# A state-space and expert block on one core: softplus with tokens on partitions, summed by transposes on TensorE

### Which function is being tuned?

```python
def _mamba_dir(x, inW, convW, convB, xpW, dtW, dtB, Alog, Dp, outW):
    xi, z = jnp.split(jnp.einsum('bld,ed->ble', x, inW), 2, axis=-1)
    u = silu(conv(xi) + convB)
    dt, Bm, Cm = jnp.split(jnp.einsum('bld,ed->ble', u, xpW), [8, 24], axis=-1)
    delta = jax.nn.softplus(jnp.einsum('blr,dr->bld', dt, dtW) + dtB)
    A = -jnp.exp(Alog)
    def step(h, ins):
        d_t, B_t, C_t, u_t = ins
        h = h * jnp.exp(d_t[:, :, None] * A) + (d_t * u_t)[:, :, None] * B_t[:, None, :]
        return (h, jnp.einsum('bdn,bn->bd', h, C_t))
    ...
topk_vals, topk_idx = jax.lax.top_k(tokens @ router_w.T, 2)
weights = jax.nn.softmax(topk_vals, axis=-1)
out = sum over the two picked experts of weight * expert(token)
```

### What does the change do?

Tokens instead of channels are on the partitions from the dt product to Ln. The bias comes in as a ninth row of the weights against a row of ones. The three terms are added on TensorE: 12 accumulating transposes for each half of the channels, then a ScalarE copy from PSUM into delta. The product with u stays on GpSimd; the correction stays on VectorE with its signs turned. Routing has fewer operations. The tables of pieces are new.

```diff
-PE_SIDE: ... 8: "ln2T/0", 10: "hid0a/1 router/0 hid0b/1", 11: "gr0/1 hid1a/0 eo0/1 hid1b/0", 13: "eo1/1 hid2a/1 gr1/1", ...
+PE_SIDE: ... 9: "ln2T/1 hid0a/1 router/0 deB0/0 hid0b/1", 11: "gr0/1", 13: "deB1/1 gr1/0", 14: "hid1a/0 eo0/1 hid1b/0 eo1/1", ... 27: "deF0/1 deF1/0 hid6a/1 ..."
-ACT_SIDE: ... 7: "dtB1 zB0 xn1 spBexp spBadd", ... 11: "spBln mod1", 12: "mod2 raw0a uDB raw0b", 14: "gapexp gr0 gelu0 ...", ...
+ACT_SIDE: ... 9: "zB1 spBexp", 11: "spBadd xn2 mod1", 13: "mod2 spBln raw0a", 14: "uDB raw0b deB0 gr0 deB1 gapexp", ... 29: "deF0", 30: "deF1", ...
-DVE_SIDE = {3: "ln1", 4: "res", 7: "corrB", 11: "routeA", 13: "routeB", 14: "comb0", 15: "comb1", ... 27: "corrF", ...}
-POOL_SIDE = {1: "finish", 8: "root1", 10: "root2", 11: "dB0", 14: "dB1", 15: "dB2", 29: "dF0", 30: "dF1", 31: "dF2"}
+DVE_SIDE = {0: "ln1", 5: "res", 11: "corrB", 12: "routeA", 14: "routeB comb0", 16: "comb1", ... 28: "corrF comb4 comb5", ...}
+POOL_SIDE = {4: "finish", 5: "root1", 8: "root2", 14: "duB", 31: "duF"}
...
             def dt(dst, q, d, k):
                 pe.wait_ge(xdbl_done, q + 1)
-                nc.tensor.matmul(dst, dtw[32:32 + DTR, d, k * P:(k + 1) * P], xdbl[32:32 + DTR, :],
-                                 start=True, stop=True).then_inc(dt_full, 1)
+                for h in range(2):
+                    at = (2 * k + h) * P
+                    last = nc.tensor.matmul(dst[:, h * DI:(h + 1) * DI], xdbl[32:33 + DTR, at:at + P],
+                                            dtwb[32:33 + DTR, d, :], start=True, stop=True)
+                last.then_inc(dt_full, 1)
+
+            def de(dst, q, k):
+                if k == 0:
+                    pe.wait_ge(corr_done, q + 1)
+                    pe.wait_ge(expln_s, 3 * (q + 1))
+                for part in (sp_r, sp_e, sp_l):
+                    for s in range(TT):
+                        last = nc.tensor.matmul(dst[:, s * P:(s + 1) * P], part[:, s, k * P:(k + 1) * P], ident,
+                                                start=(part is sp_r and s == 0), stop=(part is sp_l and s == TT - 1),
+                                                is_transpose=True)
+                last.then_inc(de_full, 1)
...
+            def delta_copy(src, q, d, k):
+                act.wait_ge(de_full, ND * q + k + 1)
+                nc.scalar.copy(delta[:, d, k, :], src).then_inc(delta_done, 1)
...
             def route_b(c):
                 dve.wait_ge(gap_exp, c + 1)
                 nc.vector.tensor_scalar(gate[:, :, 0:1], gap_e[:], 1.0, None, ALU.add)
-                reciprocal, gate * gap_e, two is_equal, pick * gate, pick0 + pick1
+                pick1 * gap_e, reciprocal, pick0 + pick1, times reciprocal (one is_equal moved to route_a)
...
-            def delta_part(q, d, part):
-                if part == 0:
-                    nc.gpsimd.tensor_tensor(sp_r[:], sp_r[:], sp_e[:], ALU.subtract).then_inc(delta_s, 1)
-                elif part == 1:
-                    nc.gpsimd.tensor_tensor(delta[:, d], sp_l[:], sp_r[:], ALU.add).then_inc(delta_s, 1)
-                else:
-                    nc.gpsimd.tensor_tensor(du[:, d], delta[:, d], u[:, d], ALU.mult).then_inc(delta_s, 1)
+            def du_step(q, d):
+                pool.wait_ge(delta_done, ND * (q + 1))
+                nc.gpsimd.tensor_tensor(du[:, d], delta[:, d], u[:, d], ALU.mult).then_inc(du_done, 1)
```

More of the change, by code:

```diff
@@ L32 @@
 MODS = 7
-DPARTS = 3
 EPS = 1e-5
@@ L36 @@
 ROOT = 6
-ROUTE = 2 * TT + 7
+ROUTE = 2 * TT + 6
 XR = 2 * NS + DTR
@@ L57 @@
+ACT_SIDE = {3: "uB0 uB1", 4: "yB0 yB1", 5: "xn1 att xdB", 6: "dtB0", 7: "zB0 dtB1", 9: "zB1 spBexp", 11: "spBadd xn2 mod1", 13: "mod2 spBln raw0a", 14: "uDB raw0b deB0 gr0 deB1 gapexp", 15: "gelu0 gelu1a", 16: "gr1 gelu1b gr2", 19: "raw2a gr3 raw2b yF0 yF1", 21: "uF0 zF0 uF1 zF1", 23: "xdF gelu2 gelu3a gelu3b", 24: "dtF0", 26: "dtF1 spFexp spFadd spFln", 28: "raw4a raw4b gelu4 gelu5a gelu5b", 29: "deF0", 30: "deF1", 31: "raw6a raw6b gelu6 gelu7a gelu7b uDF"}
 DVE_PRE = {1: "gateB", 17: "gateF"}
[L58 removed]
@@ L59 @@
-POOL_SIDE = {1: "finish", 8: "root1", 10: "root2", 11: "dB0", 14: "dB1", 15: "dB2", 29: "dF0", 30: "dF1", 31: "dF2"}
-SP_SIDE = {3: "x1", 5: "x_in", 10: "rowsB", 15: "store", 28: "rowsF"}
+DVE_SIDE = {0: "ln1", 5: "res", 11: "corrB", 12: "routeA", 14: "routeB comb0", 16: "comb1", 24: "comb2", 25: "comb3", 28: "corrF comb4 comb5", 31: "comb6 comb7"}
+POOL_SIDE = {4: "finish", 5: "root1", 8: "root2", 14: "duB", 31: "duF"}
+SP_SIDE = {0: "x_in", 6: "x1", 8: "store", 9: "rowsB", 29: "rowsF"}
 FFN = [f"hid{e}{h}" for e in range(NE) for h in "ab"] + [f"eo{e}" for e in range(NE)]
@@ L65 @@
          + [f"gelu{e}{h}" for e in range(1, NE, 2) for h in "ab"] + [f"comb{e}" for e in range(NE)])
-NEXT = ("ln1T convF0 convF1 zF0 zF1 xdF dtF0 dtF1 xn1 mod1 uF0 uF1 uDF spFexp spFadd spFln ln1 corrF root1 dF0 dF1 dF2 x_in rowsF").split()
+NEXT = ("ln1T convF0 convF1 zF0 zF1 xdF dtF0 dtF1 xn1 mod1 uF0 uF1 uDF spFexp spFadd spFln ln1 corrF root1 deF0 deF1 duF x_in rowsF").split()
 ONCE = ["gr0", "gr1", "gr2", "gr3"]
@@ L101, in emptied @@
     k = int(use[-1])
+    if use.startswith("de"):
+        return "delta_done", ND * q + k + 1
     if use.startswith("conv"):
@@ L147, in build @@
         zeros = sb("zeros", [P, ND * CB])
+        minus_one = sb("minus_one", [P, 1])
+        dtwb = sb("dtwb", [2 * 32, 2, DI])
         held = sb("held", [P, 4])
@@ L164, in build @@
         xdbl = sb("xdbl", [P, CT])
[L165 to L168, removed]
+        sp_e = sb("sp_e", [P, TT, DI])
+        sp_1 = sb("sp_1", [P, TT, DI])
+        sp_l = sb("sp_l", [P, TT, DI])
+        sp_r = sb("sp_r", [P, TT, DI])
         delta = sb("delta", [P, 2, ND, CT])
@@ L197, in build @@
         gap_e = sb("gap_e", [P, TT, 1])
-        gate = sb("gate", [P, TT, 3])
+        gate = sb("gate", [P, TT, 2])
         pick = sb("pick", [P, 2, TT, NE])
@@ L224, in build @@
         uD_done, uD_read = sem("uD_done"), sem("uD_read")
-        expln_s, corr_done, delta_s = sem("expln_s"), sem("corr_done"), sem("delta_s")
+        expln_s, corr_done, delta_done = sem("expln_s"), sem("corr_done"), sem("delta_done")
+        de_full, du_done, dtb_full, dtwb_s, ones_set = (sem("de_full"), sem("du_done"), sem("dtb_full"),
+                                                           sem("dtwb_s"), sem("ones_set"))
         b_loaded = [sem(f"b_loaded{r}") for r in range(RING)]
@@ L242, in build @@
                  "att_done": att_done, "x1_done": x1_done, "h2T_done": h2T_done, "hT_done": hT_done,
-                 "y2_done": y2_done, "xdbl_done": xdbl_done, "u_done": u_done, "sz_done": sz_done, "dt_act": dt_act}
+                 "y2_done": y2_done, "xdbl_done": xdbl_done, "u_done": u_done, "sz_done": sz_done, "dt_act": dt_act,
+                 "delta_done": delta_done}
         block = ctx.enter_context(nc.Block())
@@ L465, in side @@
                         xd(dst, q, d)
+                    elif use.startswith("de"):
+                        de(dst, q, int(use[-1]))
                     elif use.startswith("conv"):
@@ L504, in _ @@
             tap_row(1)
+            for j in range(2 * ND):
+                last = nc.tensor.matmul(yT[:, j // 2, j % 2 * P:(j % 2 + 1) * P],
+                                        field("dtb")[:, j:j + 1].to_broadcast([P, P]), ident, start=True, stop=True,
+                                        is_transpose=True)
+            last.then_inc(dtb_full, 1)
             pe.wait_ge(mods_s, 1)
@@ L514, in _ @@
             zz(bank["0"], 0, 0, 1, 0)
+            pe.wait_ge(dtwb_s, 2)
             dt(bank["1"], 0, 0, 0)
@@ L517, in _ @@
             dt(bank["0"], 0, 0, 1)
+            pe.wait_ge(dt_act, 2 * ND)
+            de(bank["1"], 0, 0)
+            de(bank["0"], 0, 1)
             def last_fills(i, skip):
@@ L523, in _ @@
             pe.wait_ge(wconv_s, 4)
-            iteration(0, {"0": ("dt_act", 2 * ND), "1": ("dt_act", ND)}, AFTER, first=True)
+            iteration(0, {"0": ("delta_done", ND), "1": ("delta_done", 1)}, AFTER, first=True)
             pe.wait_ge(w_late, 16)
@@ L596, in xdbl_copy @@
                 act.wait_ge(xd_full, q + 1)
+                if isinstance(q, int) and q == 0:
+                    act.wait_ge(ones_set, 1)
                 if not (isinstance(q, int) and q == 0):
@@ L603, in dt_acts @@
                 if k == 0 and not (isinstance(q, int) and q == 0):
-                    act.wait_ge(delta_s, DPARTS * (q - 1) + 2)
-                nc.scalar.activation(sp_e[:, k, :], src, ACT.Abs, bias=dtb[:, d, k:k + 1]).then_inc(dt_act, 1)
-                nc.scalar.activation(sp_r[:, k, :], src, ACT.Relu, bias=dtb[:, d, k:k + 1]).then_inc(dt_act, 1)
+                    act.wait_ge(de_full, ND * q)
+                rows = src.rearrange("p (s e) -> p s e", s=2)
+                nc.scalar.activation(sp_e[:, 2 * k:2 * k + 2, :], rows, ACT.Abs).then_inc(dt_act, 1)
+                nc.scalar.activation(sp_r[:, 2 * k:2 * k + 2, :], rows, ACT.Relu).then_inc(dt_act, 1)
```

(51 more changed lines are left out.)

8 lines of the change are left out of this document (1 added, 7 removed).

### Where does the old version spend its time?

The page is one execution under the profiler, slowest core; times in us unless marked ns, Lnnn a source line. Parts: engine busy times, 40 slices in busy tenths (PEclk is TensorE's granted clock), DMA queues, the critical chain, the costliest instruction groups (busy, mean ns, idle before and its releaser), DMA issues.

```text
span 1330.3 us, 15379 instructions
## 1 busy us (share of the span) xinstructions
PE 946.5 (71%) x4380; PEld 646.0 (49%) x4380; DVE 1149.1 (86%) x1208; ACT 869.4 (65%) x1252; POOL 952.3 (72%) x418
## 2 busy tenths in 40 slices
PE   7456647577866877578675777578776787865768
PEld 4244434455544553446444555455544555544546
DVE  2898798989999888998989999898989989999933
ACT  5574737768585875859567685857848596665623
POOL 0886597867897768965878678876778677887510
PEclk9766758789877988789787898878886798868879
DMA  4444433453443524444344434444343342544200
GB/s 162 132 108 115 123 111 105 110 119 112 128 118 100 129 72 142 115 118 126 97 111 111 120 114 125 108 106 113 93 133 109 105 131 72 150 112 127 80 17 8
DMA packets 78441, 145.96 MB, mean 110 GB/s; under 512 B 8880, under 2 KB 8880, under 8 KB 78256
## 3 DMA queue, kind: packets, MB, share of 16 engines
q1 hardware_dynamic: 78384, 145.34, 39.4%
HBM read 142.16 MB, written 3.15 MB: 109 GB/s over the span
## 4 chain that ended last, share of the span: by engine, by line
PE 28%; DVE 27%; issue 21%; ACT 20%; POOL 2%; DVEq 1%; DMA 1%; ACTq 0%; POOLq 0%; SPq 0%
DVE hc L842 12%; DVE state L834 9%; ACT decay L634 6%; PE bank L412 6%; PE yT L378 5%; PE bank L341 5%; PE bank L421 3%; ACT L634 3%; DVE acc L912 2%; POOL drive L1043 2%; PE bank L349 2%; PE bank L356 2%; PE bank L393 1%; PE decay L412 1%; ACT L584 1%
## 5 line engine op out<-in xcount | busy, mean ns | idle before, releaser
L1043 POOL TENSOR_TENSOR drive<-du,b_sb 128x1024 f32<-128x1024 f32 x256 | 772.5, 3025 | 219.8 <-DVE state L834 188.2
L834 DVE TENSOR_TENSOR_SCAN state<-decay,drive 128x1024 f32<-128x1024 f32 x256 | 585.5, 2287 | 55.4 <-ACT decay L634 25.7
L634 ACT ACTIVATE decay<-delta,amat 128x510 f32<-128x510 f32 x512 | 330.0, 680 | 182.8 <-DVE state L834 181.3
L842 DVE TENSOR_TENSOR hc<-state,c_sb 128x1024 f32<-128x1024 f32 x256 | 400.7, 1565 | 35.5 <-PE yT L378 35.5
L378 PE MATMUL yT<-wt,hc 128*128 128x128 f32 x2048 | 314.0, 312 | 122.0 <-DVE hc L842 122.0
L378 PEld LDWEIGHTS yT<-wt,hc 128*128 128x128 f32 x2048 | 278.2, 163 | 189.2 <-DVE hc L842 153.7
L412 PE MATMUL bank<-h2T,wt 128*128 128x512 f32 x224 | 154.0, 794 | 57.6 <-DVE acc L912 46.1
L421 PE MATMUL bank<-wt,g 128*128 128x128 f32 x960 | 137.7, 308 | 57.5 <-ACT g L683 37.0
L421 PEld LDWEIGHTS bank<-wt,g 128*128 128x128 f32 x960 | 131.9, 221 | 80.4 <-issue 37.0
L341 PE MATMUL bank<-hT,wconv 128*128 128x512 f32 x256 | 132.5, 676 | 6.4 <-ACT y L642 5.0
L634 ACT ACT_TABLE_LOAD x72 | 92.4, 1283 | 1.3
(11 more groups left out here) (125 smaller groups left out, 971.3 us busy)
## 6 DMA issues: line engine op xcount, KB each, us to landing
b_sb<-bc_rows SPq DMA_DIRECT2D x256, 256.0 KB, 4.3
c_sb<-bc_rows SPq DMA_DIRECT2D x256, 256.0 KB, 3.6
wt<-wpack SPq DMA_DIRECT2D x1, 2304.0 KB, 12.3
x_in<-x_l SPq DMA_DIRECT2D x8, 256.0 KB, 5.9
x<-x_l SPq DMA_DIRECT2D x8, 256.0 KB, 2.7
out_l<-acc SPq DMA_DIRECT2D x8, 256.0 KB, 3.3
bc_rows<-xdbl SPq DMA_DIRECT2D x16, 64.0 KB, 2.8
wt<-wpack SPq DMA_DIRECT2D x1, 966.0 KB, 6.8
```

Of the source, the lines that this page charges most:

```text
L634: nc.scalar.activation(seqs(decay, r)[:, k, :, here], delta[:, d, k, :].rearrange("p (b t) -> p b t", b=CB)[:, :, here], ACT.Exp, scale=am ...
L834: nc.vector.tensor_tensor_scan(state[:, n % SB, :][:, rng], decay[:, n % DRING, :][:, rng], drive[:, r, :][:, rng], 0.0, ALU.mult, ALU.add ...
L842: nc.vector.tensor_tensor(hc[:, n % HB].rearrange("p k (b t) -> p k b t", b=CB), seqs(state, n % SB), c_sb[:, n % CRING, :].rearrange("p ( ...
L1043: nc.gpsimd.tensor_tensor(seqs(drive, r), du[:, d].rearrange("p k (b t) -> p k b t", b=CB), b_sb[:, r, :].rearrange("p (b t) -> p b t", b= ...
```

### How fast was the old version?

| what | value |
| --- | --- |
| median of 3 runs | 1332.91 us (1331.49 to 1335.73) |
| profiled execution, own time | 1332.09 us |
| its span | 1330.3 us |
| VectorE (DVE) busy | 1149.1 us, 86% |
| TensorE (PE) busy | 946.5 us, 71% |
| GpSimd (POOL) busy | 952.3 us, 72% |
| ScalarE (ACT) busy | 869.4 us, 65% |
| VectorE busy in 300 to 460 us | 149.41 of 160 us |
| scans on VectorE (L834) | 256 of 2287 ns |
| drives on GpSimd (L1043) | 256 of 3025 ns |
| mean granted TensorE clock | 0.813 |

### Did it help?

The edit hardly moved the run time (+0.37%).

The changed kernel takes 1338.01 us (median of 20 runs), the kernel before in the same series 1333.09 us (20 runs). The ratio is 1.0037, 95% interval 1.0020 to 1.0055: slower by 0.4%. The forecast was 1303 us. All executions told of here are fast ones but for a single one of the last experiment (1499.71 us at a granted clock of 0.619), which its ratio leaves out and without which its median would be 1331.52 us.

The account below looks back on a forecast made before the run. The prediction took VectorE to bound the kernel, busy 149.41 of 160 us. Its sum was 1333 - 40 - 2 + 12 + 3 = 1306, put at 1303 us for fewer stalled small VectorE operations; 8 in 10 between 1268 and 1336.

Parts of the forecast that it names:

- VectorE bounds the kernel, and much of its product hc is waiting for GpSimd: Recurrence steps: product hc costs 1565 ns, 1.20 us where GpSimd is idle; 93 us of VectorE's time is waiting.
- Taking two of three operations of each direction off GpSimd gives 40 us: GpSimd's delta work: 30 operations fewer, at about 1.3 us of product time each, give back 40 us.
- Delta comes late, and costs 1 to 2 us in each chunk, 12 us in all: Backward, stage 14: second copy behind four pieces; du and stage 15's drive wait, 1 to 2 us per chunk, 12 in all.
- The strongest way to the other side: TensorE delays delta by 4.5 us per direction: TensorE held behind correction and logarithm: 16 x 4.5 = 72 us against 42 saved, about 1363 us; slower overall 0.18.
- The shorter routing gives 1 to 2 us: Routing: its shorter form saves 1 to 2 us, entered as 2 in the sum.
- The transposes and copies are mostly hidden: Per direction, 24 more TensorE transposes, about 3 us, and two ScalarE copies of 0.58 us, mostly hidden in idle time.
- The start gets 3 us longer: Start of the kernel: it gets longer and adds 3 us to the time.

Follow-up runs that it names:

- the last experiment: Changed kernel with stages 0 to 15 placed as before the change and only delta's transposes and copies late, against the kernel before: 1331.75 us, ratio 0.9990.

### Why was the prediction wrong?

The main cause of the measured outcome: the change gives back what it saves because it delivers the backward direction's delta about as late as it can be used, right at the end of the direction before. Stages 13 and 14, where it is handed over, last 16.7 us in a chunk against 11.3 in the old kernel. The cost of this is shown by a pair of kernels, both with all of the change's arithmetic and with the pieces of stages 0 to 15 placed as in the old kernel: with delta's sum made about four stages earlier than in the change it takes 1295.26 us, 3.0% less than the old kernel; with only the summing transposes and the two delta copies put late it takes 1331.75 us. The old kernel takes 1333.09, the change as given 1338.01.

This pair differs from the change in other pieces too, and there is a second loss. Stage 31, ahead of which the forward delta is handed over, takes 10.8 us per chunk in the change and 7.3 in the old kernel, and 7.3 and 7.2 in the pair. In the change GpSimd runs four drives there without a gap, in the pair it stops after two, because the piece that finishes an earlier chunk's output stands earlier in its order. At the end of the third chunk the product then lasts 3.32 us in the change and 1.20 in the pair's faster kernel, and VectorE's wait for issue 4.10 us against 2.25, for which the trace shows no cause. That the longer run of drives is the reason for the first is read from the traces; no run moved that piece alone, and no run made delta early with the rest of the change's order kept.

- *VectorE bounds the kernel, and much of its product hc is waiting for GpSimd.* Right. The product's mean fell from 1565 to 1468 ns when GpSimd lost 30 operations. At the hand-over of the third chunk two routing operations still end just ahead of GpSimd's drives (412.43 and 414.75 us, the drives at about 412.5 and 415.0).
- *Taking two of three operations of each direction off GpSimd gives 40 us.* Right in kind, too large. The old kernel without those two sums, and nothing added, took 1305.95 us: 27 us (ratio 0.9796). The product gave back 57 us there, but the correction, which had missed GpSimd, grew from 1219 to 2300 ns, and VectorE's idle time rose from 181 to 206 us. What an engine stops waiting for here it partly waits for elsewhere.
- *Delta comes late, and costs 1 to 2 us in each chunk, 12 us in all.* This is the step that failed. The dependence was seen, and it was priced as one short wait. Measured by putting only delta late, it is 29 to 37 us, or 4 to 5 us in each of seven chunks: 36.5 us between the medians (1331.75 - 1295.26), 29 between the profiled executions, whose granted TensorE clocks were nearly equal (0.849 and 0.855). What the other 8 us come from is open; the clock is one candidate. The term left out two things. First the chain: from the end of the second copy to the end of the first drive behind du it takes 4.9 us (407.64 to about 412.5 us in the change), and the next scan cannot start before. Second, what a starved GpSimd does when it is released: in the change it has been idle up to 17.3 us, and runs du and five drives without a gap for 15 us; in the kernel with only delta late it is idle up to 9.1 us and runs du and three drives for 10 us. In both, two routing operations on 32 elements per partition last 2.0 us on average in place of 0.2, 32 us in all against 3.
- *The strongest way to the other side: TensorE delays delta by 4.5 us per direction.* It named the right place, and the backward hand-over lost about that, 5.3 us in each chunk. But delta is as late in the forward direction of the kernel of 1295.26 us (GpSimd waits 53.3 us for it there, 7.5 to 7.9 us each time), and that kernel is fast: the 3.6 us that the change loses in stage 31 need something besides. And ScalarE's wait for TensorE, the mechanism that was named, is not needed: in the kernel of 1331.75 us the sums are ready ahead of the copies.
- *The shorter routing gives 1 to 2 us.* Not in this place: two of its operations took 32 us in all beside GpSimd's burst. With delta early the same operations took 0.2 us. New routing against old, all else equal, was not tried.
- *The transposes and copies are mostly hidden.* Right, given the kernel of 1295.26 us, which has all of them. Twelve transposes take 1.5 us at a granted clock of 1.00 and 2.8 us at 0.50, and a delta copy 0.59 us. *The start gets 3 us longer.* Right: the first scan starts at 41.05 us, before at 38.26.

The loss can't be put down to one engine. When GpSimd was freed from the wait for delta (du made from u alone, in the changed kernel) the routing stalls vanished and the kernel was still slower than the old one, 1342.03 us: VectorE waited 30.7 us for the first expert, which stood behind the same late copy on ScalarE, and the early du pushed the correction from 1219 to 3231 ns. When routing was moved out of the burst in the changed kernel, it took 1330.22 us: VectorE's busy time fell by 37 us and its wait for the drive behind du rose by 41. When the second half of the sum alone was moved ahead in TensorE's order in the changed kernel, the second copy came 1.6 us earlier in stage 14 (2.7 us behind the start of its scan in place of 4.3, mean of chunks 2 to 8), that stage got 1.4 us shorter, and the kernel took 1323.0 us: lateness of delta is paid almost in full. The largest gain, to 1295.26 us, came with delta itself early and the other pieces of stages 0 to 15 back in their old places.

The Trainium skill, page "SBUF — State Buffer", section "SBUF: two separate sides", says that VectorE and GpSimd share one pair of ports under an exclusive lock for a whole instruction, and that VectorE needs it in a two-port mode, or with two SBUF inputs against a GpSimd operation that reads SBUF. The traces agree: wexp, with two such inputs, lasts 2.28 us beside a drive and 0.19 us without, while the scan, which reads decay from PSUM, has a mean of 2287 to 2289 ns in all these kernels.

### What carries over to other kernels?

When work moves off one engine through others, price the time at which its result arrives, not only the work: look at which pieces stand behind it in each in-order queue. An engine that feeds a ring and is starved can come back with a burst as long as the ring, or longer, so everything that contends with it should stand before its release or well behind it. A piece that waited in a stall may only have hidden a wait behind it: move the source, then the symptoms. And when two kernels differ in many pieces, compare them stage by stage, since equal totals can be made up of different losses.

### What did the runs show of the hardware?

GpSimd's drive lasts 3.2 to 3.3 us where it alternates with VectorE's product, but at the backward hand-over du and the drives behind it run at 2.34 us and 2.5 us each in the burst. Between du and the first drive two small operations of VectorE (pick, reciprocal) passed, from 410.00 to 410.30 us; the next, on 32 elements, then lasted 2.22 us, until just ahead of the end of that drive. A product that runs into the burst lasts 3.32 us in place of 1.20. One operation on 4 elements per partition can so cost as much as a scan over 1024: 2.31 us against 2.29.

Twelve accumulating float32 transposes that add three terms into one bank took 1.5 us on TensorE at a granted clock of 1.00 (2.4 GHz; 405.54 to 407.01 us), and 2.8 us at 0.50 (1.2 GHz; 398.23 to 401.05 us).
